# Quantising feed-forward weights in the turned layout, with group sums made by a product with a block of ones

**Trace summary.** How to read it: one execution, slowest core, us unless ns; L and a number is a source line. 1 busy time by engine, 2 the same in 40 slices (tenths; PEclk the granted TensorE clock), 3 DMA queues, 4 the chain that set the end, 5 groups by cost and what they waited for, 6 DMA issues and landing times. The chain is left out here.

```text
span 916.1 us, 15439 instructions; the slowest of 8 cores (909.6 to 916.1 us)
## 1 busy us (share of the span) xinstructions
PE 860.1 (94%) x5070; PEld 678.1 (74%) x5070; DVE 673.8 (74%) x1600; ACT 514.2 (56%) x1064; POOL 383.5 (42%) x475
## 2 busy tenths in 40 slices
PE   7979999998999999998999999989999999999897
PEld 6757687776777777776776777767767778768785
DVE  4765689998775899998667999986669777753333
ACT  3454368777442788875426777854258556631412
POOL 1456125665762365666631665666422001010012
PEclk9999999999999999999999999999999999999999
DMA  8625122224120222233211222242012221130730
GB/s 231 206 78 187 35 70 70 75 96 127 50 64 11 72 97 70 76 79 119 56 36 64 68 94 75 70 139 58 24 46 72 86 69 47 36 127 1 206 118 7
DMA packets 42208, 75.88 MB, mean 83 GB/s; under 512 B 4560, under 2 KB 16848, under 8 KB 41104
## 3 DMA queue, kind: packets, MB, share of 16 engines
q1 hardware_dynamic: 42128, 74.89, 26.4%
HBM read 64.26 MB, written 10.62 MB: 82 GB/s over the span
## 5 line engine op out<-in xcount | busy, mean ns | idle before, releaser
L796 ACT CAST x_pT_hi<-x_ps_pT 128x512 fp32r<-128x512 f32 x256 | 149.4, 584 | 135.1 <-PE x_ps_oT L629 123.9
L604 PE MATMUL x_ps_s<-x_kT_hi,x_q 128*128 128x512 f32 x512 | 209.2, 414 | 13.1 <-DVE x_max_new L961 10.4
L976 DVE TENSOR_TENSOR x_pT_lo<-x_ps_pT,x_pT_hi 128x512 fp32r<-128x512 f32 x256 | 175.5, 687 | 47.2 <-ACT x_pT_hi L796 45.3
L617 PE MATMUL x_ps_pT<-all_ident,all_p 128*128 128x128 f32 x1024 | 153.9, 273 | 4.9 <-DVE x_pT_lo L976 4.9
L617 PEld LDWEIGHTS x_ps_pT<-all_ident,all_p 128*128 128x128 f32 x1024 | 126.0, 141 | 39.2 <-DVE x_pT_lo L976 9.0
L781 ACT ACTIVATE all_p<-all_p,x_max_new 128x1024 f32<-128x1024 f32 x128 | 147.5, 1153 | 5.9 <-DVE x_max_new L961 5.7
L604 PEld LDWEIGHTS x_ps_s<-x_kT_hi,x_q 128*128 128x128 f32 x512 | 96.1, 188 | 49.0 <-DVE x_max_new L961 14.5
L629 PE MATMUL x_ps_oT<-x_pT_hi,x_v_hi 128*128 128x512 f32 x256 | 121.6, 475 | 1.0 <-ACT x_oT L802 1.0
L961 DVE CUSTOM_DVE_ANT_0 all_p<-x_ps_s,all_mask,x_max_mid 128x512 f32<-128x512 f32 x128 | 94.6, 744 | 14.4 <-PE x_ps_s L604 14.0
L961 DVE CUSTOM_DVE_ANT_0 all_p<-x_ps_s,all_mask,x_max_old 128x512 f32<-128x512 f32 x128 | 94.7, 744 | 9.7 <-DMA all_mask<-in_mask 5.2
L629 PE MATMUL x_ps_oT<-x_pT_lo,x_v_hi 128*128 128x512 f32 x256 | 101.1, 395 | 0.0
(11 more groups left out here) (223 smaller groups left out, 1741.9 us busy)
## 6 DMA issues: line engine op xcount, KB each, us to landing
x_q<-q_dram SPq DMA_DIRECT2D x30, 512.0 KB, 3.7
all_tw<-in_ffn_w SPq DMA_DIRECT2D x48, 256.0 KB, 2.6
x_c_in<-in_context SPq DMA_DIRECT2D x32, 256.0 KB, 3.2
ternary_dram<-x_trT SPq DMA_DIRECT2D x48, 128.0 KB, 1.8
all_p<-in_Wq SPq DMA_DIRECT2D x4, 1024.0 KB, 18.2
q_dram<-x_q SPq DMA_DIRECT2D x8, 512.0 KB, 3.0
all_mask<-in_mask SPq DMA_DIRECT2D x8, 512.0 KB, 7.0
x_c_in<-in_Wo SPq DMA_DIRECT2D x8, 512.0 KB, 3.6
```

The source lines that it names most:

```text
L604: last = nc.tensor.matmul(ps_s[n % 2][:, :], q[:, unit % 2, a, r * P:(r + 1) * P], b[:, u // QT, c * BANK:(c + 1) * BANK], start=(k == 0), ...
L617: last = nc.tensor.transpose(ps_pT[n % 2][:, r * P:(r + 1) * P], p[:, u % 2, r, e * P:(e + 1) * P], ident[:, :])
L796: nc.scalar.copy(pT_hi[:, n % 2, :], ps_pT[n % 2][:, :]).then_inc(pT_hi_done, 1)
L976: nc.vector.tensor_tensor(pT_lo[:, n % 2, :], ps_pT[n % 2][:, :], f32(pT_hi[:, n % 2, :]), ALU.subtract).then_inc(pT_lo_done, 1)
```

**Starting point.**

- time, median of 3 runs: 920.7 us (917.92 to 921.66)
- the profiled execution's own time: 917.88 us
- its span on the slowest core (0): 916.1 us; the cores 909.6 to 916.1 us
- mean granted TensorE clock of the cores: 0.991 to 0.996
- PE busy: 860.1 us (94%)
- DVE busy: 673.8 us (74%)
- ACT busy: 514.2 us (56%)
- POOL busy: 383.5 us (42%)
- stretch 180 to 240 us: PE, DVE, ACT, POOL busy: 55.22, 54.44, 42.83, 38.13 us of 60
- stretch 720 to 780 us: PE, DVE, ACT, POOL busy: 58.54, 45.16, 36.60, 4.81 us of 60
- L1003, DVE, addition of a piece, mean of 48: 482 ns
- L819, ACT, copy of the turned piece, mean of 48: 593 ns

**Reference program.**

```python
def ternary_quant(w_fp32, g=64):
    w = w_fp32.astype(jnp.bfloat16)
    w_g = w.reshape(-1, g)
    scale = jnp.clip(jnp.mean(jnp.abs(w_g), axis=-1, keepdims=True), 1e-08, None)
    q = jnp.clip(jnp.round(w_g / scale), -1, 1)
    w_hat = (q * scale).reshape(w.shape)
    return w + jax.lax.stop_gradient(w_hat - w)

x = x + xattn(layernorm(x), ctx_2048, mask, ...)   # 16 heads, 4 of keys and values
x = x + diff_attn(layernorm(x), ...)
gu = einsum('bsd,hd->bsh', layernorm(x), ternary_quant(w_gate_up))
gate, up = split(gu, 2)
hn = rms_norm(silu(gate) * up)
x = x + einsum('bsh,dh->bsd', hn, ternary_quant(w_proj))
```

**Patch.** The host hands the weights over turned, so that a group lies along partitions. ScalarE takes the absolute value and the sign straight from the loaded fp32 piece, TensorE sums the groups by one product with a block matrix of ones (each sum then stands on all 64 partitions of its group), VectorE scales the sums out of the accumulator and makes one comparison, `abs > scale - abs`, and GpSimd makes the difference ahead of it and three operations behind it. The cast, the reduction along the free axis, the two small operations, the addition, the transposes and the copy out of the accumulator go away. A part now has twelve pieces, begun at steps 0, 3, 6, 9, 13, ... to 35, in all four parts; the stages follow at lags of 3, 5, 6, 7, 8 and 11 steps. Declarations are left out below.

```diff
@@ -103,13 +103,14 @@
     order = []
 
 
-    ternary_lag = {"Qa": 2, "Qb": 6, "Qc": 7, "Qd": 8, "Qe": 11, "Qf": 13}
+    ternary_lag = {"Qb": 3, "Qc": 5, "Qd": 6, "Qe": 7, "Qf": 8, "Qg": 11}
+    per_part = PIECES // PARTS
+    ternary_begin = [p * STEPS + 13 * j // 4 for p in range(PARTS) for j in range(per_part)]
 
     def ternary(step):
         for what, lag in ternary_lag.items():
-            i, early = divmod(step - lag, 4)
-            if early == 0 and 0 <= i < PIECES:
-                order.append((what, 0, i))
+            if step - lag in ternary_begin:
+                order.append((what, 0, ternary_begin.index(step - lag)))
 
 
     early = {47: "C0", 48: "C1", 49: "C2", 50: "K0", 52: "K1", 54: "X0 K2", 56: "V0 C3 X1", 57: "K3", 58: "V1 C4 X2",
...
@@ -487,11 +480,11 @@
                         sp.dma_start(sub, ins["subln_w"]).then_inc(d_small_in, 16)
                 elif what == "X" and part * ET + i == PARTS * ET - 1:
                     load_output_weights(0)
-                elif what == "Qa":
+                elif what == "Qb":
                     load_ternary(i + 1)
-                elif what == "Qf":
-                    sp.wait_ge(trT_done, i + 1)
-                    sp.dma_start(ternary_dram[i], trT[:, i % 2, :]).then_inc(t_stored[i % 2], 16)
+                elif what == "Qg":
+                    sp.wait_ge(tr_done, i + 1)
+                    sp.dma_start(ternary_dram[i], tr[:, i % 2, :]).then_inc(t_stored[i % 2], 16)
                 elif what == "P" and i % 2 == 1 and i + 1 < NH:
                     load_output_weights((i + 1) // 2)
                 elif what == "O" and i == 2 * QT - 1:
...
@@ -637,13 +630,11 @@
                         last = nc.tensor.transpose(ps_turn[:, r * P:(r + 1) * P], oT[:, r * P:(r + 1) * P],
                                                    ident[:, :])
                     last.then_inc(oN_ps, 1)
-                elif what == "Qf":
-                    pe.wait_ge(tr_done, i + 1)
-                    wait_free(v_free, trT_done, i + 1)
-                    for c in range(DC):
-                        last = nc.tensor.transpose(ps_v[:, :].bitcast(BF16)[:, c * P:(c + 1) * P],
-                                                   tr[:, c * P:(c + 1) * P], ident16[:, :])
-                    last.then_inc(trT_ps, 1)
+                elif what == "Qc":
+                    pe.wait_ge(tabs_done, i + 1)
+                    wait_free(turn_free if tsum_bank(i) is ps_turn else v_free, tscale_done, i + 1)
+                    nc.tensor.matmul(tsum_bank(i)[:, :], blocks[:, :], tabs[:, i % 2, :], start=True, stop=True)\
+                      .then_inc(tsum_ps, 1)
                 elif what == "O":
                     pe.wait_ge(joined, part * UNITS + i + 1)
                     wait_free(turn_free, oF_lo_done, i + 1)
...
@@ -807,16 +798,13 @@
                         act.wait_ge(joined, unit)
                     nc.scalar.copy(oN[:, :], ps_turn[:, :]).then_inc(oN_done, 1)
                 elif what == "Qb":
-                    act.wait_ge(tw16_done, i + 1)
-                    if i >= 1:
-                        act.wait_ge(that_done, i)
-                    nc.scalar.activation(tbig[:, :], tw16[:, i % 3, :], ACT.Abs).then_inc(tabsolute_done, 1)
-                    nc.scalar.activation(tsign[:, :], tw16[:, i % 3, :], ACT.Sign).then_inc(tsign_done, 1)
-                elif what == "Qf":
-                    act.wait_ge(trT_ps, i + 1)
+                    act.wait_ge(tw_in, (i + 1) * 16)
                     if i >= 2:
-                        act.wait_ge(t_stored[i % 2], i // 2 * 16)
-                    nc.scalar.copy(trT[:, i % 2, :], ps_v[:, :].bitcast(BF16)[:, 0:BANK]).then_inc(trT_done, 1)
+                        act.wait_ge(tback_done, i - 1)
+                    nc.scalar.activation(tabs[:, i % 2, :], tw[:, :], ACT.Abs).then_inc(tabs_done, 1)
+                    if i >= 2:
+                        act.wait_ge(tkept_done, i - 1)
+                    nc.scalar.activation(tsign[:, i % 2, :], tw[:, :], ACT.Sign).then_inc(tsign_done, 1)
                 elif what == "P":
                     g, r = i // GROUP, i % GROUP
                     if g >= 2:
...
@@ -975,32 +963,16 @@
                     dve.wait_ge(pT_hi_done, n + 1)
                     nc.vector.tensor_tensor(pT_lo[:, n % 2, :], ps_pT[n % 2][:, :], f32(pT_hi[:, n % 2, :]),
                                             ALU.subtract).then_inc(pT_lo_done, 1)
-                elif what == "Qb":
-
-
-                    slot = i % 2
-                    dve.wait_ge(tw16_done, i + 1)
-                    nc.vector.tensor_reduce(tabs[:, :], grouped(tw16[:, i % 3, :]), AX.X, ALU.add,
-                                            apply_absolute_value=True).then_inc(tabs_done, 1)
-                    dve.wait_ge(tabs_done, i + 1)
+                elif what == "Qc":
+                    dve.wait_ge(tsum_ps, i + 1)
                     if i >= 1:
-                        dve.wait_ge(tmag_done, i)
-                    nc.vector.tensor_scalar(tscale[:, slot, :], tabs[:, :], 1.0 / QG, 1e-8, ALU.mult, ALU.max)\
+                        dve.wait_ge(tdelta_done, i)
+                    nc.vector.tensor_scalar(tscale[:, :], tsum_bank(i)[:, :], 1.0 / QG, 1e-8, ALU.mult, ALU.max)\
                       .then_inc(tscale_done, 1)
-                    dve.wait_ge(tscale_done, i + 1)
-                    nc.vector.tensor_scalar(tlimit[:, :], tscale[:, slot, :], 257.0 / 512.0, None, ALU.mult)\
-                      .then_inc(tlimit_done, 1)
-                elif what == "Qc":
-                    dve.wait_ge(tlimit_done, i + 1)
-                    dve.wait_ge(tabsolute_done, i + 1)
-                    nc.vector.tensor_tensor(grouped(tbig[:, :]), grouped(tbig[:, :]), over_group(tlimit[:, :]),
-                                            ALU.is_gt).then_inc(tbig_done, 1)
                 elif what == "Qe":
-
                     dve.wait_ge(tdelta_done, i + 1)
-                    if i >= 1:
-                        dve.wait_ge(trT_ps, i)
-                    nc.vector.tensor_tensor(tr[:, :], tw16[:, i % 3, :], that[:, :], ALU.add).then_inc(tr_done, 1)
+                    nc.vector.tensor_tensor(tkeep[:, :], tabs[:, i % 2, :], tdelta[:, :], ALU.is_gt)\
+                      .then_inc(tkeep_done, 1)
                 elif what == "P":
                     slot, r = i // GROUP % 2, i % GROUP
                     dve.wait_ge(w_hi_done, 2 * DC + i + 1)
...
@@ -1080,12 +1052,19 @@
             nc.gpsimd.memset(ones[:, :], 1.0).then_inc(ready, 1)
             nc.gpsimd.memset(ident[:, :], 0.0).then_inc(cleared, 1)
             nc.gpsimd.memset(ident16[:, :], 0.0).then_inc(cleared, 1)
+            nc.gpsimd.memset(blocks[:, :], 0.0).then_inc(blocks_done, 1)
             pool.wait_ge(cleared, 2)
             for a in (ident, ident16):
                 nc.gpsimd.affine_select(out=a[:, :], in_=a[:, :], compare_op=ALU.not_equal, fill=1.0, base=0,
                                         pattern=[[-1, P]], channel_multiplier=1).then_inc(ready, 1)
             nc.gpsimd.memset(total[:, :, :], 0.0).then_inc(init_done, 1)
             nc.gpsimd.memset(max_old[:, :, :], HUGE).then_inc(init_done, 1)
+            pool.wait_ge(blocks_done, 1)
+            pool.wait_ge(init_done, 2)
+            for half in range(2):
+                nc.gpsimd.memset(blocks[half * QG:(half + 1) * QG, half * QG:(half + 1) * QG], 1.0)\
+                  .then_inc(blocks_done, 1)
+            pool.wait_ge(blocks_done, 3)
             pool.wait_ge(ready, 5)
             pool.wait_ge(init_done, 2)
             for what, part, i in order:
...
@@ -1148,11 +1127,6 @@
                     pool.wait_ge(o_scaled, unit + 1)
                     pool.wait_ge(oN_done, unit + 1)
                     nc.gpsimd.tensor_tensor(o[:, i, :], o[:, i, :], oN[:, :], ALU.add).then_inc(joined, 1)
-                elif what == "Qa":
-                    pool.wait_ge(tw_in, (i + 1) * 16)
-                    if i >= 3:
-                        pool.wait_ge(tr_done, i - 2)
-                    nc.gpsimd.tensor_copy(tw16[:, i % 3, :], tw[:, :]).then_inc(tw16_done, 1)
                 elif what == "n":
                     pool.wait_ge(d_mv_done, i + 1)
                     nc.gpsimd.tensor_scalar(d_veps[:, i:i + 1], d_mv[:, i, 1:2], LN_EPS, None, ALU.add)\
...
@@ -1161,18 +1135,24 @@
                     nc.gpsimd.tensor_tensor(d_rstd[:, i:i + 1], d_veps[:, i:i + 1], neghalf[:, 0:1], ALU.pow)\
                       .then_inc(d_rstd_done, 1)
                 elif what == "Qd":
-                    slot = i % 2
-                    pool.wait_ge(tbig_done, i + 1)
+                    pool.wait_ge(tscale_done, i + 1)
                     if i >= 1:
                         pool.wait_ge(tr_done, i)
-                    nc.gpsimd.tensor_tensor(grouped(that[:, :]), grouped(tbig[:, :]),
-                                            over_group(tscale[:, slot, :]), ALU.mult).then_inc(tmag_done, 1)
```

(46 more changed lines are left out.)

**Forecast.** The prediction took TensorE to bound the kernel where the change acts. It summed 3 us of TensorE's own work and 7 us of its waits for VectorE to 10 us, giving 911 us, between 898 and 926 us.

**Outcome.** The edit saved 0.82% of the run time.

The median is 912.2 us against 920.7 us before; the ratio is 0.9918, with a 95% interval from 0.9891 to 0.9944. The profile of the changed kernel is that of core 1, span 909.5 us (all cores 904.3 to 909.5 us).

A forecast was written before the change was run, and what follows sets the result against it.

The forecast's parts named there:

- TensorE bounds the kernel, and what helpers save counts only where it waits: Where the change acts, TensorE is busy 860.1 of 916.1 us; helper savings count only where TensorE waits for them.
- The transposes go, a product comes: 3 us: On TensorE, transposes of 19.0 us go and 48 products come, 11.0 us in the tail; 8 us by busy time, counted 3.
- VectorE saves 0.68 us a piece, 32 us in 48: VectorE loses 0.675 + 0.695 + 0.482 us a piece, gains a scaling at 0.695 and a comparison at 0.482.
- A third of the 20 us that TensorE waited for VectorE comes back, 7 us, with the projection stretches emptied: TensorE's two largest cross-attention waits for VectorE, 10.4 and 9.6 us, shrink by a third; projection stretches lose the quantisation.
- The rival: GpSimd is nearly full and holds VectorE up, 935 us: GpSimd's four operations delay VectorE half a microsecond at each of 48 pieces, TensorE behind: about 935 us; slower given 0.16.

**Why the prediction was right.**

The kernel went from 920.7 to 912.2 us (ratio 0.9918, interval 0.9891 to 0.9944); the forecast was 911 us. Cross attention goes through the context in four parts of 64 steps, each part in 8 units; the pieces of the quantisation began in the first three parts, and begin in all four now. The main cause is the cheaper piece: with the new quantisation on the old places alone the kernel took 909.3 us against 920.7 (ratio 0.9871, 0.9825 to 0.9917). In the trace that is 3.3 us for each of the three parts in which pieces began and 0.6 us in the last, 10.5 us together, and this is the size of the forecast's sum, 3 us for TensorE's own work and 7 us for its waits. The new places add two effects that nearly cancel: each of the three first parts becomes another 3.1 us shorter, and the last part 12.4 us longer. The forecast had the first of these within its 7 us and left the second out. So its mechanism, a cheaper piece on engines that TensorE waits for, is borne out, but that the places changed the time by so little was luck.

- **TensorE bounds the kernel, and what helpers save counts only where it waits.** Right. VectorE has 65.6 us less to do, and the kernel became 8.5 us shorter.
- **The transposes go, a product comes: 3 us.** Right in size, not by its working. The forecast set the busy times of a similar product in the tail (11.0 us) against those of the transposes (19.0 us) and discounted the difference. The new products are busy 18.6 us, so by these busy times there is next to no gain. The starts show it: from the piece's first instruction to the next step's second score product it was 0.52 us where nothing was waited for, and is 0.46 us, some 3 us in 48 pieces. The Trainium skill says so of this number (Trainium Kernel Development and Optimization, Performance Expectations): as matmuls are pipelined, their busy time is a poor measure of how near a kernel is to its bound. The trace agrees: 18.6 against 19.0 us of busy time beside a stream that is 0.06 us shorter at each piece.
- **VectorE saves 0.68 us a piece, 32 us in 48.** Right in the prices that it named, and short by two operations: the scaling took 0.680 us (forecast 0.695), the comparison 0.471 us (0.482), but two small operations that also go, 0.222 and 0.171 us, were not counted. The pieces' work on VectorE fell from 107.8 to 55.2 us, 1.10 us a piece.
- **A third of the 20 us that TensorE waited for VectorE comes back, 7 us, with the projection stretches emptied.** Undersized. The two waits fell from 20.0 to 8.7 us on core 0, whose rows the forecast read, and from 15.4 to 9.5 us on core 1. The cheaper piece by itself brought some 7 us of shorter waits (10.5 us less the 3 us of the transposes, an estimate), and the emptied steps brought as much again. They show in the seventh unit of a part, where the next part's projections begin: 24.00 us before, 20.53 us after, 23.94 us with the new piece on the old places and 20.55 us with the old piece on the new ones. So this gain, some 10 us in three parts, is of the places alone.
- **What the last part pays was left out.** This is the step that failed. The forecast took twelve pieces out of crowded stretches and never put them down again. In the last part no piece had begun; with twelve, its units 2 to 6 went from 96.99 to 108.75 us. The too small gains and the missing cost offset each other.
- **The rival: GpSimd is nearly full and holds VectorE up, 935 us.** The mechanism is there and small. VectorE waits 18.2 us in all for GpSimd's difference; with GpSimd's four operations left out, units 2 to 6 of a middle part took 78.77 instead of 80.33 us, about 5 us in three parts. Half a microsecond at each of 48 pieces did not reach TensorE.

Why the last part pays 11.8 us for work that costs TensorE 3.1 us of busy time is settled only in part. The trace of the changed kernel puts 10.2 us of TensorE's waits on the accumulator that the sums share there with the turning of the attention output. It is not the cause: with the sums left out of the last part, its units 2 to 6 took 108.62 us, and TensorE waited at other places. ScalarE's operations on the pieces account for about 2.5 us: with them alone the units took 99.52 us instead of 96.99, and without them 106.34 instead of 108.75. The other 9.4 us stay nearly whole when any one of the rest is taken away: 108.62 us without the sums, 109.19 us without VectorE's operations (and up to 113.8 us on other cores), 106.88 us without GpSimd's. So they come from the product, VectorE's and GpSimd's operations together. That a delay of one engine hides that of another fits this, but which of them would have to go together was not tried, and the cause stays open there. One thing that moved is seen: VectorE's split of the output weights took 0.710 us in the last part before, 0.871 us after, and 1.237 us without VectorE's own pieces, while without GpSimd's operations it took 0.736 us.

Whether the old places would be the better ones for the new piece is not shown by the times: 909.3 us there, 912.2 us in the change, with ratios whose intervals overlap. The traces put the old places ahead by about 3 us, 12.4 us in the last part against three times 3.1 us.

**What to carry to other kernels.**

Moving side work out of a crowded stretch is half of a sum: price the stretch that receives it too, by the time between the same two events with and without it, since a stretch in which every helper engine has idle time can still become longer, here by 11.8 us. Price a piece where nothing is waited for: the mean over all places would have made 0.13 us of the 0.06 us that the transposes cost. Test a cheaper piece and its new place apart; the old piece on the new places took 980.7 us, the new one 912.2 us. A wait that the trace names is where a delay surfaces: take it away before it is called the cause, as here 10.2 us of named waits went and no time with them.

**What the runs showed of the hardware.**

VectorE's split of the output weights in the last part, an operation with both inputs in SBUF, waits out an operation of GpSimd that already runs. Its 144 operations in nine traces, one core of each kernel here, part cleanly. The 85 with no GpSimd operation beside them took 0.67 to 0.70 us, and so did the 14 during which one began. Of the 45 that found one running, 8 took 0.68 us, with its end within 0.14 us of their start, and 37 took 0.89 to 1.67 us and ended 0.54 to 0.55 us after it. (The profile's spans on GpSimd are rough, but this distance is steady.) In the changed kernel, for example (start us, length us), GpSimd first and then VectorE first:

```profile
737.38 1.17 POOL L1141 TENSOR_TENSOR x_tdelta<-x_tscale,x_tabs 128x512 bf16<-128x512 bf16 x1
737.66 1.43 DVE L979 TENSOR_TENSOR x_w_lo<-x_c_in,x_w_hi 128x512 fp32r<-128x512 f32 x1
...
740.62 0.68 DVE L979 TENSOR_TENSOR x_w_lo<-x_c_in,x_w_hi 128x512 fp32r<-128x512 f32 x1
740.78 1.54 POOL L1145 TENSOR_TENSOR x_tdelta<-x_tabs,x_tdelta 128x512 bf16<-128x512 bf16 x1 [2.23 <-DVE x_tkeep L974]
```

So the mean goes by how many of the 16 find GpSimd running and are held up, 1 before, 6 after and 11 without VectorE's own pieces, and not by how busy GpSimd is: with the old pieces on the new places GpSimd was busy 59 of 128 us, 2 were held up, and the mean was 0.749 us. VectorE's operation on an accumulator and an SBUF input (x_cT_lo in the profile) kept its length, 741 ns before and 744 ns after. The Trainium skill (SBUF — State Buffer, SBUF: two separate sides) states that VectorE and GpSimd share a pair of ports, held for a whole instruction, and that an operation of VectorE with two SBUF inputs takes part in this against a GpSimd operation that reads SBUF; the traces agree with that in these lengths.
